# Expert biases copied into PSUM ahead of the products, in place of products with picked rows

**Profile.** How to read it: one execution, slowest core, us unless ns; L and a number is a source line. 1 busy time by engine, 2 the same in 40 slices (tenths; PEclk the granted TensorE clock), 3 DMA queues, 4 the chain that set the end, 5 groups by cost and what they waited for, 6 DMA issues and landing times. The chain is left out here.

```text
span 1094.7 us, 22152 instructions
## 1 busy us (share of the span) xinstructions
PE 732.1 (67%) x5722; PEld 446.5 (41%) x5722; DVE 624.9 (57%) x1963; ACT 424.7 (39%) x945; POOL 336.6 (31%) x372
## 2 busy tenths in 40 slices
PE   2222199999998008658999999522207999999920
PEld 1111066666665004223453444421104666666610
DVE  6778055666655585347767672372603566665537
ACT  2433055555554011204645464111104555555510
POOL 3667323333333003440000000055651333333310
PEclk9999999999999558766999999755558999999975
DMA  9664523333332744320111110222233333333257
GB/s 315 222 216 157 157 62 96 89 96 87 91 92 56 247 117 122 110 77 17 47 32 33 32 33 3 78 72 92 97 114 102 95 95 93 91 94 95 73 154 230
DMA packets 113461, 114.32 MB, mean 104 GB/s; under 512 B 38836, under 2 KB 100765, under 8 KB 113344
## 3 DMA queue, kind: packets, MB, share of 16 engines
q1 hardware_dynamic: 95008, 73.82, 24.0%
q0 software_dynamic: 13728, 34.64, 8.8%
q10 hardware_dynamic: 4608, 4.46, 1.2%
HBM read 60.89 MB, written 55.56 MB: 106 GB/s over the span
## 5 line engine op out<-in xcount | busy, mean ns | idle before, releaser
L321 POOL DMA_INDIRECT y_rows<-y_m,goal_m x158 | 155.7, 985 | 318.5 <-ACT y_m L480 302.7
L388 PE MATMUL banks<-w1s,rT_m 128*128 x948 | 233.3, 383 | 0.0
L672 DVE TENSOR_SCALAR b_m<-banks 128x256 f32<-128x256 f32 x158 | 67.1, 425 | 195.9 <-ACT p_m L466 120.7
L315 POOL DMA_INDIRECT x_rows<-row_m,row_to_m x128 | 131.9, 1030 | 120.8 <-DVE row_to_m L630 83.3
L1199 DVE CUSTOM_DVE_ANT_0 junk<-banks,maskq 128x128 bf16<-128x128 f32 (+3 forms) x256 | 115.6, 488 | 45.0 <-PE banks L1048 42.0
L388 PEld LDWEIGHTS banks<-w1s,rT_m 128*128 128x128 f16 x948 | 93.5, 99 | 96.4 <-issue 3.3
L410 PE MATMUL banks<-w2s,hT_m 128*128 x948 | 129.2, 273 | 0.0
L459 ACT ACTIVATE rT_m<-banks 128x512 f16<-128x512 f16 x158 | 93.2, 591 | 78.0 <-issue 77.9
L1168 ACT ACTIVATE probs<-banks 128x1024 f32<-128x1024 f32 (+3 forms) x128 | 86.1, 703 | 88.6 <-PE banks L1084 88.5
L466 ACT ACTIVATE p_m<-banks 128x256 f32<-128x256 f32 x158 | 60.7, 384 | 115.9 <-PE banks L388 115.9
L410 PEld LDWEIGHTS banks<-w2s,hT_m 128*128 128x128 f16 x948 | 92.6, 98 | 8.9
(11 more groups left out here) (164 smaller groups left out, 1069.3 us busy)
## 6 DMA issues: line engine op xcount, KB each, us to landing
rows_m<-x_rows SPq DMA_DIRECT2D x158, 128.0 KB
arena_m<-y_rows SPq DMA_DIRECT2D x32, 512.0 KB, 5.9
arena_m<-in_w SPq DMA_DIRECT2D x16, 512.0 KB, 7.5
x_rows<-pad ACTq DMA_DIRECT2D x32, 136.0 KB, 2.3
arena_m<-in_w SPq DMA_DIRECT2D x16, 256.0 KB, 8.1
qk_split<-w_raw SPq DMA_DIRECT2D x32, 128.0 KB
x_rows<-pad SPq DMA_DIRECT2D x2, 2040.0 KB, 10.0
q_stack<-qk_split SPq DMA_DIRECT2D x32, 96.0 KB
```

What stands on the lines that cost most here:

```text
L315: pool.indirect_dma_start(x_rows[m], bass.IndirectOffsetOnAxis(ap=row_to[:, i, k:k + 1], axis=0), row[:, i % NR, :], None).then_inc(scatte ...
L321: pool.indirect_dma_start(y_rows[m], bass.IndirectOffsetOnAxis(ap=goal[:, c, :], axis=0), y[:, n % NY, :], None, bounds_check=K * T - 1, o ...
L388: mm = pe.matmul(o, rT[:, n % 2, 2 * r + k, :], w1s[:, bass.ds(e, 1), k, w, :], start=False, stop=(k == HC - 1 and w == 1))
L672: dve.tensor_scalar(b[:, n % 2, :], bank[2 + n % 2][:, INNER:], (LIMIT + 1.0) * S, (1.0 - LIMIT) * S, ALU.min, ALU.max).then_inc(ev("b"), 1)
```

**Old kernel.**

| | us |
|---|---|
| median of 3 runs | 1094.74 |
| lowest, highest | 1091.74, 1097.23 |
| the profiled execution's own time | 1096.36 |
| its span in the profile | 1094.7 |

**Task.**

```python
def _L0_ffn_ref(x, norm_w, gate_w, gate_b, w1, b1, w2, b2):      # E = 16 experts, TOP_K = 4, I = 256
    xf = x.reshape(M, H)
    t = xf * jax.lax.rsqrt(jnp.mean(xf * xf, axis=-1, keepdims=True) + EPS) * norm_w
    logits = t @ gate_w.T + gate_b
    vals, idx = jax.lax.top_k(logits, TOP_K)
    gates_k = jax.nn.softmax(vals, axis=-1)
    G = jnp.zeros((M, E), x.dtype).at[jnp.arange(M)[:, None], idx].set(gates_k)
    h = jnp.einsum('mh,eoh->emo', t, w1) + b1[:, None, :]
    a = jnp.minimum(h[..., ::2], LIMIT)
    b = jnp.clip(h[..., 1::2], -LIMIT, LIMIT)
    act = a * jax.nn.sigmoid(ALPHA * a) * (b + 1.0)
    y = jnp.einsum('emi,edi->emd', act, w2) + b2[:, None, :]
    delta = jnp.einsum('me,emd->md', G, y)
    return x + delta.reshape(B, S, H)

x = x + 0.5 * _L0_ffn_ref(_layernorm(x), norm_w, gate_w, gate_b, w1, b1, w2, b2)
x = x + _L0_attn_ref(_layernorm(x), Wqkv, bqkv, Wo, bo)
x = x + 0.5 * _L0_ffn_ref(_layernorm(x), norm_w, gate_w, gate_b, w1, b1, w2, b2)
```

**Modification.** The first bias (512 values) and the second (256 values) of every expert are scaled once, stored to DRAM and loaded again with every partition holding all 16 experts' biases (768 x 16 float32 a partition, 6.3 MB), once for each expert stage. In a slot VectorE copies the expert's 512 values into the PSUM bank of the first products, and ScalarE copies 256 values into the bank of the second; both read the expert's number from the slot table. The two bias matmuls of a slot go, and the other matmuls add onto what the copy put there (all with start=False). Four matmuls of ones ahead of the loop write each of these banks once. In VectorE's order the copy for slot s + 2 stands behind the low parts of slot s; in ScalarE's order the copy for slot s stands behind the result of slot s - 2. The constants `pick` and `bias` and what made them are gone.

```diff
...
         w2s = keep("w2s", [P, E, 2, 2, H], f16)
-        bias = keep("bias", [P, 2 * INNER + H], f16)
-        pick = keep("pick", [P, E, P], f16)
+        bias_scaled = nc.dram_tensor("bias_scaled", (E, 2 * INNER + H), f32, kind="Internal").ap()
         ones16 = keep("ones16", [P, P], f16)
...
 
+                arena = tmp("arena", [P, E * (2 * INNER + H)])
                 stats = tmp("stats", [P, NT, 6])
...
                 drop = tmp("drop", [P, NT])
-                u = tmp("u", [P, NU, H])
+                u = arena[:, -NU * H:].rearrange("p (c n) -> p c n", c=NU)
                 uT = tmp("uT", [P, 2, HC, P])
...
 
-                arena = tmp("arena", [P, NS * (N1 + N2)])
+                up_bias = arena[:, 0:E * 2 * INNER].rearrange("p (e n) -> p e n", e=E)
+                down_bias = arena[:, E * 2 * INNER:].rearrange("p (e n) -> p e n", e=E)
                 back = arena[:, 0:2 * K * TPB * H].rearrange("p (c k t h) -> p c k t h", c=2, k=K, t=TPB)
                 stage = [arena[:, j * (N1 + N2):(j + 1) * (N1 + N2)] for j in range(NS)]
-                bias_raw = rows[:, :, :].rearrange("p c n -> p (c n)").bitcast(f32)[:, 0:2 * INNER + H]
+                bias_raw = rows[:, :, :].rearrange("p c n -> p (c n)").bitcast(f32)[0:E, 0:2 * INNER + H]
+                bias_loaded = [ev(f"bias_loaded{e}") for e in range(E)]
 
...
                             sp.dma_start(stage[j % NS][:, N1:], w2[j]).then_inc(w_loaded[j % NS], 16)
+
+                        def load_bias(e):
+                            if e == E - NU:
+                                for done in ("u_turned", "row_hi", "row_lo"):
+                                    sp.wait_ge(ev(done), NT)
+                            sp.dma_start(up_bias[:, e, :], spread(bias_scaled[e, 0:2 * INNER])).then_inc(bias_loaded[e], 16)
+                            sp.dma_start(down_bias[:, e, :], spread(bias_scaled[e, 2 * INNER:])).then_inc(bias_loaded[e], 16)
 
...
                                         sp.dma_start(dst, src).then_inc(ev("inputs_loaded"), 16)
-                            sp.wait_ge(ev("bias_zeroed"), 1)
-                            for at in (0, 32):
-                                sp.dma_start(bias_raw[at:at + E, 0:2 * INNER], b1).then_inc(ev("b_loaded"), 16)
-                                sp.dma_start(bias_raw[at:at + E, 2 * INNER:], b2).then_inc(ev("b_loaded"), 16)
+                            sp.dma_start(bias_raw[:, 0:2 * INNER], b1).then_inc(ev("b_loaded"), 16)
+                            sp.dma_start(bias_raw[:, 2 * INNER:], b2).then_inc(ev("b_loaded"), 16)
                             sp.wait_ge(ev("later_constants"), 2)
...
                                 load_weights(j)
+                            sp.wait_ge(ev("b_scaled"), 1)
+                            sp.dma_start(bias_scaled, bias_raw).then_inc(ev("bias_stored"), 16)
+                            sp.wait_ge(ev("bias_stored"), 16)
+                            sp.wait_ge(ev("lo_split"), E)
+                        for e in range(E):
+                            load_bias(e)
                         sp.wait_ge(ev("slot_tab"), 1)
...
                             pe.wait_ge(ev("rT"), n + 1)
-                            if n >= 2:
-                                pe.wait_ge(ev("b"), n - 1)
+                            pe.wait_ge(ev("up_bias"), n + 1)
                             if m == 0 and n < E:
...
                             o = bank[2 + n % 2][:, :]
-                            pe.matmul(o, pick[:, bass.ds(e, 1), :].rearrange("p o n -> p (o n)"), bias[:, 0:2 * INNER],
-                                      start=True, stop=False)
                             for k in range(HC):
...
                                     mm = pe.matmul(o, rT[:, n % 2, 2 * r + k, :], w1s[:, bass.ds(e, 1), k, w, :], start=False,
-                                                   stop=(k == HC - 1 and w == 1))
+                                                   stop=(k == HC - 1 and w == 1), skip_group_check=True)
                             mm.then_inc(ev("up"), 1)
...
                             pe.wait_ge(ev("hT"), n + 1)
-                            if n >= 2:
-                                pe.wait_ge(ev("y"), n - 1)
+                            pe.wait_ge(ev("down_bias"), n + 1)
                             o = bank[6 + n % 2][:, 0:H]
-                            pe.matmul(o, pick[:, bass.ds(e, 1), :].rearrange("p o n -> p (o n)"), bias[:, 2 * INNER:],
-                                      start=True, stop=False)
                             for k in range(2):
...
                                     mm = pe.matmul(o, hT[:, n % 2, 2 * r + k, :], w2s[:, bass.ds(e, 1), k, w, :],
-                                                   start=False, stop=(k == 1 and w == 1))
+                                                   start=False, stop=(k == 1 and w == 1), skip_group_check=True)
                             mm.then_inc(ev("down"), 1)
...
                         if m == 0:
-                            pe.wait_ge(ev("bias_split"), 1)
-                            pe.wait_ge(ev("later_constants"), 8)
+                            pe.wait_ge(ev("later_constants"), 4)
+                        for o in (2, 3, 6, 7):
+                            pe.matmul(bank[o], ones16[:, :], ones16[:, :].unsqueeze(1).broadcast_to([P, 4, P]),
+                                      start=True, stop=True).then_inc(ev("banks_written"), 1)
                         held = {}
...
                                            ACT.Copy).then_inc(ev("h_hi"), 1)
+
+                        def expert(n):
+                            return act.value_load(slot_tab[0:1, 2, n:n + 1], min_val=0, max_val=E - 1)
+
+                        def down_bias_in(n, e):
+                            if n < E:
+                                act.wait_ge(bias_loaded[n], 32)
+                            if n < 2:
+                                act.wait_ge(ev("banks_written"), 4)
+                            else:
+                                act.wait_ge(ev("y"), n - 1)
+                            act.activation(bank[6 + n % 2][:, 0:H], down_bias[:, bass.ds(e, 1), :].rearrange("p o n -> p (o n)"), ACT.Copy).then_inc(ev("down_bias"), 1)
 
...
                             act.dma_start(x_rows[m][bass.ds(first, P), :], pad[:, :]).then_inc(padded[e], 16)
+                        act.wait_ge(ev("slot_tab"), 1)
+                        for n in range(2):
+                            down_bias_in(n, expert(n))
                         rows_out(0)
...
                                 y_out(s - 2)
+                                if s < SLOTS:
+                                    down_bias_in(s, expert(s))
                             if m == 0 and split < E:
...
 
+                        def expert(n):
+                            return dve.value_load(slot_tab[0:1, 2, n:n + 1], min_val=0, max_val=E - 1)
+
+                        def up_bias_in(n, e):
+                            if n < E:
+                                dve.wait_ge(bias_loaded[n], 32)
+                            if n < 2:
+                                dve.wait_ge(ev("banks_written"), 4)
+                            else:
+                                dve.wait_ge(ev("b"), n - 1)
+                            dve.tensor_copy(bank[2 + n % 2][:, :], up_bias[:, bass.ds(e, 1), :].rearrange("p o n -> p (o n)")).then_inc(ev("up_bias"), 1)
+
                         def clip_b(n):
...
                                 h_lo(s)
+                            if s + 2 < SLOTS:
+                                up_bias_in(s + 2, expert(s + 2))
                             if m == 0 and split < E:
...
```

More of the change, by code:

```diff
@@ L297, in _ @@
                             later_made = ev("later_constants")
-                            pool.memset(bias_raw[0:64, :], 0.0).then_inc(ev("bias_zeroed"), 1)
                             pool.memset(pad[:, 0:H], 0).then_inc(later_made, 1)
@@ L301, in _ @@
                             pool.memset(ident16[:, :], 0.0).then_inc(later_made, 1)
-                            pool.memset(pick[:, :, :], 0.0).then_inc(later_made, 1)
-                            pool.memset(bias[:, :], 0.0).then_inc(later_made, 1)
-                            pool.wait_ge(later_made, 5)
+                            pool.wait_ge(later_made, 3)
                             pool.affine_select(ident16[:, :], ident16[:, :], [[-1, P]], ALU.not_equal, 1.0, 0, 1)\
                                 .then_inc(later_made, 1)
[L307 to L310, removed]
                         for i in range(NT):
@@ L502, in _ @@
                                .then_inc(ev("exps"), 1)
[L503 to L506, removed]
                             if m == 0:
@@ L735, in _ @@
                             if m == 0 and g == 0:
[L736 to L742, removed]
+                                dve.wait_ge(ev("b_loaded"), 32)
```

(7 more changed lines are left out.)

**Predicted.** The prediction took VectorE to bound the slot loops at 2.57 us a slot instead of TensorE's 2.72 us. It summed 1094.7 - 24 (slots) + 5 (bias loads) to about 1076 us, between 1046 and 1110 us.

**Outcome.** Change in run time: +2.3%.

The kernel became slower: the median is 1116.74 us (1112.35 to 1122.21) beside 1091.43 us (1089.26 to 1099.01) for the kernel before, measured together. The ratio is 1.0226, with a 95% interval of 1.0198 to 1.0254, so about 25 us were lost. The profiled execution took 1111.28 us, its span 1109.6 us.

A forecast was written before the change was run, and what follows sets the result against it.

The forecast's parts named there:

- TensorE's round: Slot loops of both expert stages: without the two bias products, a slot of TensorE falls from 2.72 to 2.39 us.
- this floor: Both slot loops: TensorE's 2.39 us a slot gives back at most 52 us over 158 slots, 1043 us; hardly reached.
- the bottleneck moves to VectorE: Slot loops: VectorE sets the pace with a slot of about 2.55 to 2.6 us, taken as 2.57; ScalarE's is 2.47 us.
- the exposed register load: VectorE's slot: the part of the expert's register load that the operation ahead does not hide, 0.1 us.
- The size of the copy: VectorE's slot: copying 512 float32 costs between 0.42 and 0.85 us, taken as 0.65 us.
- VectorE's own round: Slot loop before the change: VectorE's round without its 0.88 us of idle time a slot, 1.84 us.
- The loads of the biases: Ahead of the first loop, beside the scatter: 6.3 MB of broadcast biases charged 5 us; nothing in the second stage.
- The way to the other side: VectorE's slot: load (0.29 + 0.15 us) in series with a 0.85 us copy, round 3.13 us, kernel about 1160 us; slower: 0.20.
- the 24 us forecast: Both slot loops: 0.15 us a slot given back over 158 slots, with VectorE's slot at 2.57 us.

**Why the prediction was wrong.**

The main cause of the loss: VectorE became the engine that sets the slot, and 0.37 us of its round is a register load that it sits out idle between the low parts and the bias copy. With the load taken out of VectorE's queue (every slot then copies the first bias of the same expert) the kernel took 1076 us, with the load only moved ahead of the low parts 1079 us, beside 1086 us for the kernel before and 1111 us with the load left there and ScalarE's taken out instead.

- **What was right.** The forecast said that TensorE's round falls by 0.33 us to 2.39 us without the two bias products, that this floor is not reached, and that the bottleneck moves to VectorE. The chain that ended last does pass from TensorE (22% of the span before, 6% after) to VectorE (4% before, 12% after), and VectorE's idle time ahead of the clip falls from 59.8 us in 68 slots to 0.7 us in 75.
- **The step that failed: the exposed register load.** The part of it that the operation ahead does not hide was put at 0.1 us a slot, a figure that came from no row. On VectorE the read and the register operations take 0.31 + 0.19 + 0.02 + 0.06 = 0.58 us, and with what passes between them the copy starts 0.76 us after the low parts, which take only 0.43 us; 0.37 us of idle time on average stood ahead of the copy. That is 0.27 us a slot more than forecast, 43 us in 158 slots. Taking the load out of VectorE's queue gave back about 35 us (ratio 1.0226 to 0.9901). That the 43 us are so near to the whole miss (1117 less 1076 is 41 us) is partly luck, as other terms were off too. The row of loads that was read beforehand, ScalarE's in the padding loop, is smaller: 0.29 us for the read and 0.15 us behind it would hide almost wholly under 0.43 us. It was another engine's, and VectorE's operations take longer: 0.31 and 0.19 us, where ScalarE's for the same table take 0.28 and 0.15 us in the slots.
- **The size of the copy.** It was taken as 0.65 us and took 0.695 us, 7 us more in 158 slots. A copy of half the length took 0.428 us, so 256 float32 more take 0.267 us, one element in 1.04 ns. The Trainium skill, in "VectorE: DVE Perf Modes", section "Why PSUM operands drop a tier", says that an operand in PSUM limits a float32 operation of VectorE to its 1x mode, one element a cycle; the section "Specifications" gives a clock of 0.96 GHz. By both an element takes 1.04 ns, and the trace agrees.
- **The residuals.** In 16 rounds of each stage VectorE also does a small operation on the tokens, for the sum at the end of the stage. The forecast's 1.84 us for VectorE's own round already held these as an average, so they are no further term in the sum. But they used to run in idle time, and now a round that has one takes 3.14 us on average instead of 2.76, 12 us over both stages.
- **The loads of the biases.** The forecast charged 5 us for them. Put into the kernel before by themselves they cost 0.76% (0.62 to 0.90), 8 us: in that trace the rows of the first slot go out 13.5 us after the last scatter's end, instead of 3.4 us. That the changed kernel loses these 8 us too is not shown. There VectorE also makes the table of where the padding rows go 3.8 us earlier (101.67 instead of 105.43 us), ScalarE sends these rows out earlier, and in its trace the first slot loop starts 0.7 us earlier than before. The two slot loops are 18 us longer; where the other 7 of the 25 us lost lie stays open.
- **The way to the other side.** The forecast named it: the load stands in series with the copy. That is the way it went, at a smaller price: the forecast's size for it was 0.44 us of load and 0.85 us of copy, and measured were 0.37 us exposed and 0.695 us, so its 1160 us lay far above the 1117 us measured. It had been left to the chance of 0.20 for a slower kernel.
- **Without the load the full gain is still not there.** With the load taken out of VectorE's queue the loops give back 18 us, with the load moved 21 us: less than the 24 us forecast with 0.1 us of load in the sum, and far from the 52 us of the floor. With the load moved an undisturbed round takes 2.46 us on VectorE and 2.45 us on ScalarE, above the 2.39 us estimated for TensorE, and one with a residual 2.62 us. The mean round is 2.59 us, as single ones take up to 3.49 us; what holds these up was not found.

**What to carry to other kernels.**

Work taken from the engine that sets the pace pays only as far as the engine that receives it has idle time left, and its new operation is charged with all that stands in its queue: here the read of a register from memory and the address made from it ran in order, and only what was issued before them hid a part, 0.43 of 0.76 us. So put such a load ahead of an operation that waits for another engine anyway; here this one move of a line turned a loss of 2.3% into a gain of 0.8%. When a receiving engine ends up without idle time, the small operations that it did in passing (here a residual in 16 of a stage's 79 rounds, 12 us in all) begin to cost time.

**What was not expected of the hardware.**

The read of one number from a table in SBUF into a register of VectorE's queue took 0.31 us as a median and up to 0.69 us; with half the copy its median was 0.37 us, for a reason that these runs do not show. The Trainium skill, in "DMA: Bandwidth & Descriptors", section "Latency and other measured facts", puts the floor of a tensor_load at about 600 ns; the read alone is below that here, and the read with the register operations and the address behind it comes to 0.58 us, so the measured row decides.
